# A decoder layer: the neighbour sums of the next graph layer are broadcast one step earlier, two attention outputs are normalised and projected earlier, and half of the slopes stay in PSUM

**Profile.** One profiled execution on the slowest core, in us unless ns is written; L12 is line 12 of the kernel. 1 busy time (PEld: TensorE's weight loads), 2 busy tenths in 40 slices (PEclk: granted clock), 3 DMA queues, 4 the chain that ended last, 5 costly groups with the idle time before them and its releaser, 6 DMA issues.

```text
span 601.8 us, 12518 instructions
## 1 busy us (share of the span) xinstructions
PE 439.6 (73%) x4016; PEld 286.8 (48%) x4036; DVE 400.9 (67%) x1068; ACT 322.4 (54%) x800; POOL 266.6 (44%) x326
## 2 busy tenths in 40 slices
PE   8787877697676887669966755564249999999940
PEld 4422343244443554434544434333138778878820
DVE  5979447547689768997567978862836556556526
ACT  1302421276266994558848686753317565565524
POOL 7000000148267575656657979996411122122114
PEclk9957899599786999878977575766559999999985
DMA  8431100172004887700007500001555666666424
GB/s 234 116 87 55 43 3 1 26 186 73 31 2 134 246 239 210 229 2 1 3 2 254 166 1 26 10 1 37 193 192 214 244 235 246 224 229 248 172 75 160
DMA packets 42872, 72.97 MB, mean 121 GB/s; under 512 B 4788, under 2 KB 35332, under 8 KB 39492
## 3 DMA queue, kind: packets, MB, share of 16 engines
q1 hardware_dynamic: 40152, 66.68, 35.0%
q0 software_dynamic: 1872, 5.13, 2.4%
q10 hardware_dynamic: 804, 0.60, 0.3%
HBM read 30.49 MB, written 17.65 MB: 80 GB/s over the span
## 4 chain that ended last, share of the span: by engine, by line
PE 41%; DVE 19%; POOL 12%; ACT 10%; DMA 7%; issue 6%; another core or an unknown queue 1%; SPq 1%; ACTq 1%; POOLq 0%; DVEq 0%
PE ps L1639 10%; POOL work L626 7%; DVE w L964 6%; PE ps L1652 5%; PE ps L1414 5%; ACT w L739 4%; POOL grv L623 3%; PE ps L1654 3%; PE ps L1432 2%; ACT work L755 2%; DVE work L1051 2%; PE ps L1488 2%; POOL x_rows L615 2%; DVE work L1058 2%; PE ps L1458 1%
## 5 line engine op out<-in xcount | busy, mean ns | idle before, releaser
L626 POOL TENSOR_SCALAR work<-work,grv 128x256 f32<-128x256 f32 x128 | 139.9, 1104 | 6.3
L964 DVE TENSOR_REDUCE w<-ps 128x2 f32<-128x512 f32 (+1 forms) x96 | 63.4, 687 | 38.2 <-PE ps L1348 32.8
L623 POOL TENSOR_TENSOR grv<-psums,mone 128x2 f32<-128x2 f32 x64 | 52.9, 826 | 67.6 <-ACT work L755 67.4
L1488 PE MATMUL ps<-ident,work 128*128 128x128 f32 x256 | 52.1, 339 | 36.7 <-POOL work L626 31.5
L871 ACT ACTIVATE work<-ps,b1T 128x128 f32<-128x128 f32 x184 | 52.2, 366 | 44.0 <-PE ps L1639 43.2
L739 ACT ACTIVATE w<-ps 128x512 f32<-128x512 f32 x96 | 54.2, 604 | 35.7 <-remote 13.1
L1051 DVE SCALAR_TENSOR_TENSOR work<-ps,sself,work 128x256 f32<-128x256 f32 x128 | 55.7, 476 | 26.5 <-ACT work L749 26.1
L764 ACT ACTIVATE work<-ps 128x512 f32<-128x512 f32 x64 | 38.4, 600 | 52.7 <-PE ps L1488 52.6
L755 ACT ACTIVATE work<-work,mx 128x256 f32<-128x256 f32 x128 | 63.8, 506 | 4.9 <-DVE mx L1058 4.9
L1652 PE MATMUL ps<-w,work 128*128 x184 | 61.0, 379 | 0.2 <-DVE work L1231 0.2
L1231 DVE TENSOR_TENSOR work<-work 128x512 f16<-128x512 f32 x46 | 31.7, 692 | 42.7 <-ACT work L876 42.7
(11 more groups left out here) (195 smaller groups left out, 912.9 us busy)
## 6 DMA issues: line engine op xcount, KB each, us to landing
w<-in_w SPq DMA_DIRECT2D x14, 1024.0 KB, 8.1
KS<-w SPq DMA_DIRECT2D x12, 1024.0 KB
work<-w SPq DMA_DIRECT2D x11, 1024.0 KB, 4.6
x_rows<-zero SPq DMA_DIRECT2D x8, 1161.0 KB, 10.9
work<-x_rows SPq DMA_DIRECT2D x23, 129.0 KB, 2.1
work<-in_w SPq DMA_DIRECT2D x2, 1024.0 KB, 6.8
w<-y_rows SPq DMA_DIRECT2D x8, 256.0 KB, 4.5
q_parts<-w SPq DMA_DIRECT2D x8, 192.0 KB, 2.9
```

The costliest lines, as they stand in the source:

```text
L623: nc.gpsimd.tensor_tensor(grv[:, n % 2, :], psums[:, n % RING, :], mone[:, :], ALU.pow).then_inc(recip_ready, 1)
L626: ins = nc.gpsimd.tensor_scalar(es[:, n % RING, i, :], es[:, n % RING, i, :], grv[:, n % 2, i:i + 1], None, ALU.mult)
L964: nc.vector.tensor_reduce(o, ps[:, s_bank(b, k), :].rearrange("p (h j) -> p h j", h=w), AX.X, ALU.max, negate=True).then_inc(s_free, 1)
L1488: ins = nc.tensor.transpose(ps[:, pb_bank("p", n), c0:c0 + 128], es[:, n % RING, i, 128 * jt:128 * jt + 128], ident[:, :])
```

**Old kernel.**

| what | value |
|---|---|
| median of 3 runs | 602.75 us (601.22 to 604.63) |
| profiled execution, time / span | 603.85 us / 601.8 us |
| mean granted TensorE clock | 0.817 of full speed |
| TensorE busy | 439.6 us (73%) |
| VectorE busy | 400.9 us (67%) |
| ScalarE busy | 322.4 us (54%) |
| GpSimd busy | 266.6 us (44%) |
| chain that ended last | TensorE 41%, VectorE 19%, GpSimd 12%, ScalarE 10%, DMA 7%, issue 6% |
| scaling by GpSimd (L626) | 128 instructions, 139.9 us busy, mean 1104 ns |

**Task.**

```python
x = layernorm(x + attn(x))            # out @ Wo
def gat_layer(x, adj, W, a_self, a_neigh, b):
    feat = einsum('nf,hfo->hno', x, W)
    attn_self  = einsum('hno,ho->hn', feat, a_self)
    attn_neigh = einsum('hno,ho->hn', feat, a_neigh)
    e = attn_self[:, :, None] + attn_neigh[:, None, :]
    e = leaky_relu(e, 0.2)
    e = e + -1e10 * (1.0 - adj)[None, :, :]
    alpha = softmax(e, axis=-1)
    out = einsum('hnm,hmo->hno', alpha, feat) + b[:, None, :]
    return elu(concat_heads(out))
x = layernorm(x + two_gat_layers(ctx_512, adj=x))
x = layernorm(x + moe_top2_of_8(x))
```

**Change tried.** Four things are changed. The turn of the next layer's neighbour sums goes to the head of step 6 on TensorE, their copy (`n_turned`) and first broadcast (`spread_n`) to the end of step 6, and `fifth` in step 7 to just behind the exponential. For batches 1 and 3 the second half is normalised one step earlier (5 and 37), projected in steps 6 and 38, and the residual is added there, so that `attn_norm` now stands before the mask of units 7 and 39 and not of units 8 and 40. A low part of the first expert weights that fell in a layer's last step is made one step later, behind the next layer's first mask. For the second unit of each pair the slope is written back to its PSUM bank and not to SBUF, and `spread_n` waits for the finished mask where it waited for the slope.

```diff
-NORM_STEP = {(1, 0): 3, (1, 1): 6, (2, 0): 20, (2, 1): 24, (3, 0): 35, (3, 1): 38}
-OUT_STEP = {1: 7, 2: 25, 3: 39}
+NORM_STEP = {(1, 0): 3, (1, 1): 5, (2, 0): 20, (2, 1): 24, (3, 0): 35, (3, 1): 37}
+WO_STEP = {1: 6, 2: 25, 3: 38}
+OUT_STEP = {1: 6, 2: 25, 3: 38}
...
+W1_LOW_STEP = {k + LOW_AFTER + (k % 8 == 5): e for k, e in W1_STEP.items()}
...
             for n in range(UNITS):
-                for b in at_step(OUT_STEP, n):
+                for b in at_step(OUT_STEP, n - 1):
                     inverse_root(norm_x1(b), 2, 0)
...
                         gexp(k - 1)
-                    if r in (1, 3, 5) and k + 1 < UNITS:
+                    if r in (1, 3, 5, 7) and k + 1 < UNITS:
                         fifth((k + 1) // 2)
...
-                    if r == 7 and li + 1 < len(LAYERS):
-                        fifth((k + 1) // 2)
...
+                bank = ps[:, EB[n // 2 % 2], :].rearrange("p (i j) -> p i j", i=2)
+                slope = es[:, n % RING] if it == 0 else bank
                 wait(dve, pt_full, n - RING + 1)
                 for i in range(2):
                     ins = nc.vector.scalar_tensor_tensor(
-                        out=es[:, n % RING, i, :], in0=ps[:, EB[n // 2 % 2], S * i:S * i + S],
+                        out=slope[:, i, :], in0=bank[:, i, :],
...
                     ins = nc.vector.tensor_tensor_reduce(
-                        out=es[:, n % RING, i, :], in0=es[:, n % RING, i, :], in1=Mt[:, b % 2, it, :], scale=1.0,
+                        out=es[:, n % RING, i, :], in0=slope[:, i, :], in1=Mt[:, b % 2, it, :], scale=1.0,
...
-                    if r == 7 and li + 1 < len(LAYERS):
-                        n_turned(li + 1)
...
-                    if k - LOW_AFTER in W1_STEP:
-                        low_w1(W1_STEP[k - LOW_AFTER])
+                    if r == 6 and li + 1 < len(LAYERS):
+                        n_turned(li + 1)
+                    if k in W1_LOW_STEP:
+                        low_w1(W1_LOW_STEP[k])
...
-                wait(pe, slope_done, 2 * j - 2)
+                wait(pe, masked, 2 * j - 2)
...
+                    if r == 6 and nxt < len(LAYERS):
+                        turn_n(nxt)
                     if 0 <= k - 3 < UNITS:
                         turn_p(k - 3)
+                    for b in at_step(WO_STEP, k):
+                        attn_proj(b)
...
                     if r == 6 and nxt < len(LAYERS):
-                        turn_n(nxt)
-                    if r == 7 and nxt < len(LAYERS):
                         spread_n(4 * nxt)
-                    for b, half in at_step(NORM_STEP, k):
-                        if half == 1:
-                            attn_proj(b)
```

More of the change, by code:

```diff
@@ L79, in bank_uses @@
         uses += [("mt", b) for b in at_step(MT_STEP, k)]
+        if k % 8 == 6 and k // 8 + 1 < len(LAYERS):
+            uses.append(("nT", k // 8 + 1))
         if 0 <= k - 3 < UNITS:
@@ L89, in bank_uses @@
                 uses.append(("z", nxt - 2))
-        if k % 8 == 6 and nxt < len(LAYERS):
-            uses.append(("nT", nxt))
     return uses
```

**Predicted.** Limits from 125 to 410 us: VectorE and TensorE's chain of waits, ScalarE then VectorE, finally GpSimd. 602.75 - 5 + 2 - 0.5 - 0.75 = 598.5; with something lost to hidden starts, 599.0 us, range 592.5 to 605.5 us.

**Effect.** Slower: a run takes 0.8% more time than it did.

The changed kernel takes 609.11 us (median of 8 runs, 606.73 to 610.82); the kernel before takes 604.69 us (8 runs, 601.22 to 605.35). The ratio is 1.008, with a 95% interval of 1.0061 to 1.0099: about 5 us slower, where 599.0 us was forecast.

What follows compares the result with a forecast made beforehand.

Steps and rivals of the forecast that it cites:

- TensorE waits for the split sums at the head of step 6: At layer starts with a projection: TensorE's wait, named with the mask's wait, inside a loss of 2 us in all.
- the two starts with a projection: Layer starts where the projection comes a step earlier but a mask also waits for it: loss of 1 us each.
- The broadcast one step earlier: At layer starts: VectorE's idle wait goes at all seven, hidden at some; five count about 1 us each, 5 us.
- The earlier projection and norm: At two layer starts: projection a step earlier, but unit 7's mask also waits for it; 1 us lost each.
- The low parts: In a layer's last step: moving three takes up to 2.3 us each out, GpSimd's cost stays; 0.5 us gained.
- the slope in PSUM: On GpSimd's stretch: spares VectorE SBUF traffic, up to 1 us, 0.75 us in the sum; TensorE's longer mask wait has slack.
- The strongest way to the other side: Units 7 and 39 wait, GpSimd gets two units late, about 5 us, starts give little: 606.5 us; chance of slower 0.19.

**Why the prediction was wrong.**

The main cause of the slowdown is the turn (transposition) of the next layer's split neighbour sums at the head of step 6 on TensorE. The sums are made on VectorE in that same step, after the mask of the unit; at the head the turn waits for them at all seven layer starts, 20.5 us in sum where it was 3.4 us (7.2 us with the unit's turn, which had waited for the same splitting at two starts), and the unit's turn, the scores and the values behind it wait with it. Moved alone into the kernel before, the turn at the head costs 14 us (617.82 against 603.82 us, ratio 1.0237), a wait of 6.2 us for a PSUM bank included that the changed kernel doesn't have; with the turn at the end of the step and all else of the change kept, the kernel takes 597.34 us (ratio 0.9891), 11.4 us less than the changed kernel's ratio of 1.008 stands for.

The prediction was 599.0 us, 592.5 to 605.5 us, and 609.11 us was measured. Its steps:

- *TensorE waits for the split sums at the head of step 6, and the two starts with a projection lose 1 us each.* This is the step that failed. The wait was named, but priced only where a projection stands behind it, and inside a loss of 2 us. It occurs at all seven starts, for 1.09 to 4.75 us each, and what it holds up goes on to ScalarE and GpSimd: at the fourth layer a wait of 2.11 us on TensorE became 4.60 us of idle time on GpSimd. The sum has only those 2 us for what came to some 11 us. The figures for it could have been had before: at the turn for the third layer TensorE had waited 2.36 us for the sums even at the end of the step.
- *The broadcast one step earlier gives five starts of 1 us, 5 us.* It was oversized. The earlier broadcast alone, with the turn at the end, gave about 1 us (603.22 against 603.82 us, ratio 0.9982, interval 0.9968 to 0.9997). VectorE's idle time ahead of unit 56 did fall, from 2.68 to 0.72 us, but TensorE now waited 7.9 us for the copies.
- *The earlier projection and norm turn the two starts with a projection into a loss of 1 us each.* A loss of that size or more stood only behind the waiting turn. Against the kernel before, GpSimd's unit 10, behind the first of these starts, fell back by 1.6 us from unit 5 in the changed kernel, and unit 42, behind the second, by 2.6 us from unit 37. With the turn at the end unit 10 came 4.2 us earlier; with the earlier broadcast alone it came 0.7 us later. Only the attention's schedule and the slope differ between these last two kernels up to there, and the projection began at 147.20 us in the one and at 152.24 us in the other, which points to the attention; it wasn't tried by itself. At the second start these two kernels lost 0.4 us and nothing.
- *The low parts give 0.5 us, the slope in PSUM 0.75 us.* Neither could be seen: with the low parts put back alone the kernel took 608.64 us (ratio to before 1.0065), with the slopes put back alone 608.83 us (1.0105), beside 609.11 us (1.008).
- *The strongest way to the other side: units 7 and 39 wait for projection and norm, 606.5 us.* The side was right and the cause was another: with the attention put back the kernel still took 606.93 us, ratio 1.005.

That the kernel with the turn at the end takes 597.34 us, close to the forecast of 599.0 us, is luck: of the 5 us forecast for the starts about 1 us came, and the rest came mostly at a start that was forecast to lose.

The Trainium skill, TensorE: Matmul & The Clock Gate, section Architectural detail, says that TensorE's queue can pull weight loads ahead of matmuls in flight, while ScalarE and VectorE keep strictly to their order. The trace agrees for what matters here: at the fourth layer's turn no matmul behind the waiting turn started before it (226.37, then 226.69 us), and unit 22's exponential stayed behind the late scores' on ScalarE (232.71, then 233.20 us).

What stays open is how the gain of the kernel with the turn at the end divides. It is 0.9 percentage points more than that of the earlier broadcast alone (0.9891 against 0.9982, some 5.5 us), and the attention's schedule, the low parts and the slope share it. In the two profiled executions, by the starts of GpSimd's units from 5 to 63, it is 6.8 us, and 4.9 us of that had arisen by unit 10, before any of the moved low parts had run.

**What to carry to other kernels.**

Where engines keep to their program's order, as here, an instruction that needs a result of the same step belongs behind the work that doesn't need it; moving it to the head to start its own chain earlier makes everything behind it wait too. Price such a move at every place where it occurs, by when its input is ready on the other engine and not by when its output is wanted, and follow what stands behind it to the engines that it feeds. When several moves are made at once, put each back by itself: here one of them cost some 11 us and hid a gain of about 1% in the others.

**What was not expected.**

A wait of 2.11 us on TensorE was followed by 6 us at a granted clock of 0.50, in which the values took 2.79 us and not 1.51 us. In the kernel with the turn at the head alone the same wait was followed by 6 us at 0.72 and values of 1.84 us, and GpSimd still idled 3.32 us there, so a smaller part of the low clock left most of the loss. What the wait would cost at full clock, no run shows.
